# Second-half type one-hots kept in DRAM after the first relational layer of a graph network kernel

## The chip, the cores and the metric

The kernel runs on one core of a Trainium2 chip. Its engines are TensorE (PE, with its weight loads shown apart as PEld), VectorE (DVE), ScalarE (ACT), GpSimd (POOL) and SyncE (SP), which issues nearly all DMAs. The metric is the time of one execution on the device in microseconds (us). The kernel before takes 5825.34 us (median of 2 runs, 5824.2 and 5826.49).

## The reference, cut to what matters

A graph of 3125 nodes and 100000 edges goes through two blocks. The first has three message passing layers. The second, which the change touches, has three relational layers: the source rows of the edges are summed by destination and by one of four edge types, divided by their counts and multiplied by one matrix for each type.

```
def _rgcn_layer(x, W, root, b, src, dst, edge_type, n_nodes):
    R = W.shape[0]
    seg = edge_type * n_nodes + dst
    msgs = x[src]
    agg = jax.ops.segment_sum(msgs, seg, num_segments=R * n_nodes)
    cnt = jax.ops.segment_sum(jnp.ones(seg.shape, x.dtype), seg, num_segments=R * n_nodes)
    agg = (agg / jnp.maximum(cnt, 1.0)[:, None]).reshape(R, n_nodes, -1)
    return x @ root + b + jnp.einsum('rni,rio->no', agg, W)
```

The edges and their types are the same in all three layers; only the node rows change.

## The kernel before, in words

The edges are sorted once into tiles of 128. Eight tiles are a group (one step), and a relational layer goes through NG = 148 groups. Layers 0 to 2 in the code are the message passing layers, 3 to 5 the relational ones (LAYERS = 3; the text calls them layers 3, 4 and 5). Per group the relational layers do this:

- SP loads the gather one-hots of the group from DRAM (`load_hots`, L476, 512 KB) into one of four buffers `ohT`. They were made and stored in layer 0.
- PE gathers the source rows: two matmuls per tile (`gather_tile`, L987 and L988).
- ACT casts the gathered rows, half a group at a time, from PSUM to SBUF (`keep_gathered`, L750).
- DVE makes the type one-hots: per tile one `tensor_scalar` of 128x512 that compares the numbers 0 to 511 with type times 128 plus place (`type_hots`, L1405; the first half of the group is tiles 0 to 3, the second tiles 4 to 7). They lie in one of four buffers `oh4`.
- PE sums by place and type, two groups behind the gather: four matmuls for each of four types in each half (`sum_relation`, L1026). In the order of PE's queue the two matmuls of one gather tile are followed by four of the sums, eight times per group; the text calls such a unit of six matmuls a tile unit.
- ACT copies the sums of each half out of PSUM (`keep_sums`, L758). The copy of the first half waits until POOL has added the group two before it (`added`).
- DVE joins the three parts of the sums in two additions (`join_parts`, L1416, the first waits for ACT's copy of the second half), and POOL adds the joined sums of both halves into the accumulator (L623, two additions; the first waits for the second join).

DVE's order in its loop is: first join of group g-4, first half of the hots of g, second join of g-4, second half of the hots of g. The order on each queue is that of the code; there is no scheduler. `summed`, `gathered`, `oh_made`, `acc_read`, `parts_joined` and `added` are the semaphores between the engines. After the last group of a layer PE turns and multiplies the sums by the weights (`relate`, counted by `rel_mm`), with two buffers `agg_t` that lie over the first of the `oh4` buffers.

Of the kernel before, what the change touches and what calls it, by code (L numbers as in the profile page):

```python
# [9 lines left out]
BF16 = mybir.dt.bfloat16  # L10
# [4 lines left out]
P = 128  # L15
# [3 lines left out]
GT = 8  # L19
HT = 4  # L20
# [7 lines left out]
def gnn_kernel(nc, x, src, dst, edge_attr, edge_type, W1e, b1e, W2e, b2e, W1n, b1n, W2n, b2n,  # L28
# [3 lines left out]
    R = rel_w[0].shape[0]  # L32
# [10 lines left out]
    NG = -(-((E + KEYS * (P - 1)) // P + NB * (HT - 1)) // GT)  # L43
    NG += -NG % 4
    NT = NG * GT
    QUADS = NG // 4
# [3 lines left out]
    CH = -(-NB // 4)  # L50
    ROOTS = -(-NB // 8)
    LAYERS = 3
# [9 lines left out]
    offs_d = nc.dram_tensor("offs_d", [1, NTP], I32, kind="Internal").ap()  # L62
    rows_d = nc.dram_tensor("rows_d", [2, NTP, P], BF16, kind="Internal").ap()
    hots_d = nc.dram_tensor("hots_d", [NG, P, 3 * GT * P], BF16, kind="Internal").ap()
    hots_by_group = hots_d.rearrange("g p w -> p g w")
    recs_by_group = recs.rearrange("(g p j) w -> p g (j w)", p=P, j=GT)
    rows_by_group = rows_d[:, 0:NT, :].rearrange("m (g j) p -> m g (j p)", j=GT)
# [4 lines left out]
    with ExitStack() as ctx:  # L72
# [6 lines left out]
        def sem(name):  # L79
            return ctx.enter_context(nc.semaphore(name))  # L80
# [134 lines left out]
        msum, left, parts = [], [], []  # L215
# [20 lines left out]
        oh4, gb, part_sum, agg_t = [], [], [], []  # L236
# [121 lines left out]
        rows_loaded = [sem(f"rows_loaded{s}") for s in range(4)]  # L358
        hots_stored = [sem(f"hots_stored{s}") for s in range(4)]
        hots_loaded = [sem(f"hots_loaded{s}") for s in range(4)]  # L360
        ohT_made = sem("ohT_made")
        rows_go = sem("rows_go")
        recs_go = sem("recs_go")
# [22 lines left out]
        def done(n):  # L386

            return n + 1 + PRE
# [4 lines left out]
        def half(l, g, h):  # L393
            return LAYERS * NG + rel_half(l, g, h)
# [4 lines left out]
        def _(sp):  # L399
# [99 lines left out]
            for u in range(4):  # L499
                sp.wait_ge(hots_stored[u], 16 + 16 * QUADS)  # L500
            sp.wait_ge(types_made, done(NG - 1))
            for l in range(1, 2 * LAYERS):
                if l == LAYERS:
                    sp.wait_ge(turned, done(LAYERS * NG - 1))
                with sp.Fori(0, QUADS) as i:
                    for u in range(4):
                        load_hots(l, 4 * i + u, u)
                        if l < LAYERS:
                            load_records(l, 4 * i + u, u)
            sp.wait_ge(normed, 2)  # L510
            sp.dma_start(out[0:(NB - 1) * P, :].rearrange("(b p) f -> p b f", p=P),
                         hn[:, 0:NB - 1, :]).then_inc(stored, 16)
# [116 lines left out]
        def _(act):  # L629
# [75 lines left out]
            for l in range(2 * LAYERS):  # L705
# [89 lines left out]
                if l < LAYERS:  # L795
                    for c in range(CH):
                        w = P * len(chunk(c))
                        act.wait_ge(mean_turned, CH * l + c + 1)
                        act.copy(mean_t[:, 512 * c:512 * c + w], work[c % 2][0:HID + 1, 0:w]).then_inc(mean_t_out, 1)
                    for c in range(CH):  # L800
                        w = P * len(chunk(c))
                        act.wait_ge(agg_mm, CH * l + c + 1)
                        act.copy(cat[HID:P, 512 * c:512 * c + w], work[2 + c % 2][HID:P, 0:w]).then_inc(agg_out, 1)
                    for c in range(CH):
                        w = P * len(chunk(c))
                        act.wait_ge(hidden_mm, CH * l + c + 1)
                        act.activation(hidden[:, 512 * c:512 * c + w], work[c % 2][0:HID, 0:w], ACT.Silu,
                                       bias=b1n_c[:, 0:1]).then_inc(hidden_out, 1)
                else:
                    for c in range(CH):  # L810
                        n = len(chunk(c))
                        act.wait_ge(agg_turned, CH * k + c + 1)
                        for a in range(0, 2 * n, 4):
                            b = min(a + 4, 2 * n)
                            ins = act.copy(agg_t[c % 2].rearrange("p b m n -> p (b m n)")[:, a * P:b * P],
                                           accp[c % 2][:, a * P:b * P])
                        ins.then_inc(agg_t_out, 1)
# [5 lines left out]
        def _(pe):  # L823
# [100 lines left out]
            for l in range(2 * LAYERS):  # L924
# [89 lines left out]
                                        start=j % HT == 0, stop=j % HT == HT - 1)  # L1014
                    ins.then_inc(summed, 1)

                def sum_relation(g, u, j, l=l):

                    h, r = divmod(j, R)
                    if j == 0:  # L1020
                        pe.wait_ge(oh_made, done(g + (l - LAYERS) * NG))
                        pe.wait_ge(gat_read, done(2 * (l * NG + g) + 1))
                    if r == 0:
                        pe.wait_ge(acc_read, done(half(l, g, h) - 2))
                    for t in range(HT * h, HT * h + HT):
                        ins = pe.matmul(accp[h][:, 256 * r:256 * r + K3], oh4[u][:, t, r * P:(r + 1) * P],  # L1026
                                        gb[u][:, t, :], start=t % HT == 0, stop=t % HT == HT - 1)
                    if r == R - 1:
                        ins.then_inc(summed, 1)

                def stage(g, u, i, at=None, last=False, l=l):

                    known = isinstance(g, int)
                    gathers = not known or g < NG
                    rows, dst_rows = None, None
                    if gathers:
                        rows, dst_rows = at if at else rows_of(u, False)
                        gather_ready(g, u, i)
                    if l < LAYERS:
                        if gathers:  # L1040
                            for j in range(GT):
                                gather_tile(g, u, j, rows, dst_rows)
                            turn_dst_hots(g, u)
                            load_places(g + 1, u + 1)
                        if not known or g >= LAG:
                            sum_messages(g - LAG, (u + 4 - LAG) % 4)
                    else:
                        adds = not known or g >= 2
                        for j in range(GT):
                            if gathers:  # L1050
                                gather_tile(g, u, j, rows, dst_rows)
                            if adds:
                                sum_relation(g - 2, (u + 2) % 4, j)
                            if j == 3 and gathers:
                                load_places(g + 1, u + 1)
                    return rows_of(u + 1, True) if gathers and not last else None
# [69 lines left out]
        def _(dve):  # L1126
# [205 lines left out]
            for l in range(2 * LAYERS):  # L1332
# [68 lines left out]
                def type_hots(g, u, h, l=l):  # L1401
                    if h == 0:
                        dve.wait_ge(summed, done(half(l, g - 4, 1)))
                    for j in range(HT * h, HT * h + HT):
                        ins = dve.tensor_scalar(oh4[u][:, j, :], iota_s[:],  # L1405
                                                meta_t[:, bass.ds(GT * g + j, 1), PT - HID], None, ALU.is_equal)
                    if h == 1:
                        ins.then_inc(oh_made, 1)

                def join_parts(g, u, m, l=l):  # L1410
# [8 lines left out]
                if l == 0:  # L1419
                    transposed_hots(0, 0, 0)  # L1420
                    for g in range(4):
                        transposed_hots(g + 1, (g + 1) % 4, 0)
                        messages(g, g, 0)
                    with dve.Fori(1, QUADS - 1) as i:
                        for u in range(4):
                            transposed_hots(4 * i + u + 1, u + 1, i)
                            messages(4 * i + u, u, i)
                    for g in range(NG - 4, NG):
                        if g < NG - 1:
                            transposed_hots(g + 1, (g + 1) % 4, 0)  # L1430
                        messages(g, g % 4, 0)
                elif l < LAYERS:
                    for g in range(4):
                        messages(g, g, 0)
                    with dve.Fori(1, QUADS) as i:
                        for u in range(4):
                            messages(4 * i + u, u, i)
                    what_is_left(NG - 1, 3)
                else:
                    def hots_and_parts(g, u, parts=True):  # L1440
                        for h in range(2):
                            if parts:
                                join_parts(g - 4, u, h + 1)
                            type_hots(g, u, h)

                    for g in range(4):
                        hots_and_parts(g, g, False)
                    with dve.Fori(1, QUADS) as i:
                        for u in range(4):
                            hots_and_parts(4 * i + u, u)  # L1450
                    for g in range(NG - 4, NG):
                        for h in range(2):
                            join_parts(g, g % 4, h + 1)
# [63 lines left out]
```

## Time and profile before

| | |
|---|---|
| median of the runs | 5825.34 us |
| the profiled execution / its span | 5822.01 us / 5820.3 us |
| busy in the span: PE, PEld, DVE | 78%, 66%, 74% |
| busy in the span: ACT, POOL | 50%, 54% |
| DMA in the span | 905.20 MB, mean 156 GB/s |
| share of the chain that ended last: DVE joins L1416, DVE hots L1405 | 12%, 11% |

The relational layers are the last third of the span, from about 3690 us to 5750 us. The averages of the table mix them with layers that have other limits, so the rows below are taken from stretches inside them.

### The profile page before, as it was taken

How to read it: one execution, taken by the hardware profiler on the slowest of the kernel's cores; microseconds unless marked ns; L12 is line 12 of the kernel's file. 1: busy time of each engine (PE TensorE's matmuls, PEld its weight loads, DVE VectorE, ACT ScalarE, POOL GpSimd, SP SyncE). 2: the span in 40 equal slices, each digit the busy share in tenths (PEclk: the TensorE clock that was granted, in tenths of full speed). 3: DMA queues.
4: the chain of work that ended last, by engine and by line, in shares of the span. 5: the costliest groups of instructions: out<-in, count | busy, mean ns of one | idle time of the engine just before them, and what ended most of it. 6: DMA issues, size and time to landing. Idle time of an engine off the chain costs nothing.

```text
span 5820.3 us, 159662 instructions
## 1 busy us (share of the span) xinstructions
PE 4527.6 (78%) x44470; PEld 3835.9 (66%) x44471; DVE 4312.5 (74%) x9971; ACT 2918.4 (50%) x4551; POOL 3162.9 (54%) x4371
## 2 busy tenths in 40 slices
PE   3666666660577776888878887899999999999998
PEld 2444444440456554777757776699988999889997
DVE  6444444440799996777757776799988999699996
ACT  1111111112455554676756766566655666466663
POOL 1777777770577775666646666233332333233332
PEclk9995555555899998999999999899998999899997
DMA  8111111117899995777747776233322333233331
GB/s 308 29 29 29 29 29 29 29 28 249 296 302 304 303 303 181 248 253 252 250 166 251 254 251 227 78 121 123 123 90 94 121 121 122 76 112 120 122 123 49
DMA packets 336337, 905.20 MB, mean 156 GB/s; under 512 B 69006, under 2 KB 81634, under 8 KB 336281
## 3 DMA queue, kind: packets, MB, share of 16 engines
q1 hardware_dynamic: 295222, 875.81, 45.4%
q0 software_dynamic: 38400, 28.13, 2.7%
q10 hardware_dynamic: 2658, 0.51, 0.0%
q8 instruction: 36, 0.59, 0.0%
q14 instruction: 21, 0.16, 0.0%
HBM read 717.13 MB, written 186.28 MB: 155 GB/s over the span
## 4 chain that ended last, share of the span: by engine, by line
DVE 25%; PE 23%; POOL 22%; issue 19%; DMA 4%; another core or an unknown queue 2%; ACT 2%; DVEq 2%; POOLq 2%; SPq 0%; ACTq 0%
POOL recs L538 14%; DVE arena L1416 12%; DVE arena L1405 11%; PE gat L987 5%; PE sums L1013 4%; PE gat L988 4%; PE gat L990 3%; POOL arena L558 3%; DMA arena<-recs 2%; PE sums L999 2%; ACT arena L734 2%; PE gat L1107 1%; DMA recs<-arena 1%; POOL arena L573 1%
## 5 line engine op out<-in xcount | busy, mean ns | idle before, releaser
L987 PE MATMUL gat<-table,arena 128*128 x7104 | 1769.8, 249 | 354.7 <-DVE arena L1389 170.5
L1026 PE MATMUL sums<-arena 128*128 128x192 bf16 x14208 | 1752.9, 247 | 54.3 <-ACT arena L758 46.4
L988 PE MATMUL gat<-table,arena 128*128 x7104 | 1766.0, 249 | 0.0
L623 POOL TENSOR_TENSOR arena<-arena 128x256 f32 x888 | 741.1, 835 | 1204.0 <-DVE arena L1416 1124.8
L1026 PEld LDWEIGHTS sums<-arena 128*128 128x128 bf16 x14208 | 1192.8, 98 | 150.3 <-ACT arena L758 142.1
L1405 DVE TENSOR_SCALAR arena<-iota_s,meta_t 128x512 bf16<-128x512 int16 x3552 | 1204.6, 398 | 0.0
L538 POOL DMA_INDIRECT recs<-arena x800 | 951.3, 1189 | 368.7 <-issue 368.7
L987 PEld LDWEIGHTS gat<-table,arena 128*128 128x128 bf16 x7104 | 696.1, 98 | 515.6 <-issue 281.6
L758 ACT COPY arena<-sums 128x768 f32<-128x768 f32 x888 | 717.5, 808 | 408.2 <-POOL arena L623 407.8
L990 PE MATMUL gat<-table,arena 128*128 x3552 | 885.0, 249 | 0.0
L1416 DVE TENSOR_TENSOR arena<-arena 128x512 f32<-128x512 f32 x888 | 835.2, 941 | 26.9 <-ACT arena L758 26.2
L750 ACT CAST arena<-gat 128x768 bf16<-128x768 f32 x888 | 711.9, 802 | 190.0 <-PE gat L988 189.7
L1389 DVE TENSOR_TENSOR arena<-arena,gat 128x256 f32<-128x256 f32 x1776 | 751.1, 423 | 61.0
L561 POOL TENSOR_TENSOR arena<-arena 128x512 bf16<-128x512 f32 x444 | 494.3, 1113 | 491.3 <-ACT arena L734 491.3
L988 PEld LDWEIGHTS gat<-table,arena 128*128 128x128 bf16 x7104 | 698.3, 98 | 33.4
L720 ACT COPY arena<-sums 128x1024 bf16<-128x1024 bf16 x444 | 447.9, 1009 | 408.4 <-PE sums L999 408.4
L1385 DVE TENSOR_TENSOR arena<-gat,arena 128x256 f32<-128x256 f32 x888 | 372.3, 419 | 305.4 <-PE gat L990 305.3
L868 PE MATMUL gat<-arena 25*125 25x39 bf16 x800 | 231.9, 290 | 408.2 <-DVE arena L1226 408.2
L683 ACT COPY arena<-gat 25x1000 bf16<-25x1000 bf16 x100 | 98.3, 983 | 834.6 <-PE gat L842 813.9
L1013 PE MATMUL sums<-arena 128*128 128x192 bf16 (+1 forms) x3552 | 374.9, 247 | 134.7 <-issue 66.9
L734 ACT CAST arena<-arena 128x512 bf16<-128x512 f32 x444 | 276.1, 622 | 326.0 <-POOL arena L558 324.3
L868 PEld LDWEIGHTS gat<-arena 25*125 25x125 bf16 x800 | 141.4, 177 | 451.4 <-DVE arena L1226 435.2
(184 smaller groups left out, 6124.8 us busy)
## 6 DMA issues: line engine op xcount, KB each, us to landing
arena<-hots_d SPq DMA_DIRECT2D x296, 768.0 KB, 4.4
arena<-hots_d SPq DMA_DIRECT2D x444, 512.0 KB, 3.5
arena<-recs SPq DMA_DIRECT2D x592, 272.0 KB, 3.6
hots_d<-arena SPq DMA_DIRECT2D x148, 768.0 KB, 6.7
arena<-rows_d SPq DMA_DIRECT2D x148, 512.0 KB, 8.7
recs<-arena SPq DMA_DIRECT2D x1, 40256.0 KB, 111.2
recs<-arena POOLq DMA_INDIRECT x800, 2.9
arena<-in_edge_attr_dram SPq DMA_DIRECT2D x100, 62.5 KB
```

The costliest lines, as they stand in the source:

```text
L538: pool.indirect_dma_start(recs, bass.IndirectOffsetOnAxis(ap=addr_out[s][:, j:j + 1].bitcast(U32), axis=0), rec_out[s][:, j, :], None).the ...
L623: pool.tensor_tensor(at, at, part[:, h, :, 0, :], ALU.add).then_inc(part_step if h == 0 else added, 1)
L750: act.copy(gb[u % 4][:, 4 * h:4 * h + 4, :], gat[:, 1024 * h:1024 * h + 1024].rearrange("p (j w) -> p j w", j=4) [:, :, 0:K3]).then_inc(ga ...
L758: act.copy(part_sum[u % 2][:, h, :, :, :].rearrange("p r m f -> p r (m f)"), accp[h].rearrange("p (r w) -> p r w", r=R)[:, :, 0:K3]).then_ ...
L987: pe.matmul(at, ohT[u][:, 0, tile], rows[j][0], start=True, stop=False)
L988: ins = pe.matmul(at, ohT[u][:, 1, tile], rows[j][1], start=False, stop=l >= LAYERS)
L990: ins = pe.matmul(at, ohT[u][:, 2, tile], dst_rows[j // HT], start=False, stop=True)
L1013: ins = pe.matmul(accp[u % 2][:, at:at + w], oh[u][:, j, :], parts[u][:, j, 0:w], start=j % HT == 0, stop=j % HT == HT - 1)
L1026: ins = pe.matmul(accp[h][:, 256 * r:256 * r + K3], oh4[u][:, t, r * P:(r + 1) * P], gb[u][:, t, :], start=t % HT == 0, stop=t % HT == HT - 1)
L1389: ins = dve.tensor_tensor(z[s][:, tiles, :], z[s][:, tiles, :], found_parts[:, tiles, m * HID:(m + 1) * HID], ALU.add)
L1405: ins = dve.tensor_scalar(oh4[u][:, j, :], iota_s[:], meta_t[:, bass.ds(GT * g + j, 1), PT - HID], None, ALU.is_equal)
L1416: dve.tensor_tensor(part[:, :, 0, :], part[:, :, 0, :], part[:, :, m, :], ALU.add).then_inc(parts_joined, 1)
```

## The change

In layer 3 each group's second half of the type one-hots is made as before and then also stored to a new DRAM tensor `types_d` (512 KB per group, 148 groups). DVE waits, before it writes a buffer again, until the store of the group four before has landed. In layers 4 and 5 DVE makes only the first half; SP loads the second half from `types_d`, two groups behind its loads of the gather hots, and PE waits for that load before the second half of the sums. SP's queue in layer 3 has one store per group behind the load of the gather hots three groups ahead. ACT, once, waits for the stores of the buffer under `agg_t`, and SP waits for `rel_mm` before the first load of layers 4 and 5. The first four groups of each layer and its last ones are written out apart from the loop.

The core of the diff:

```
+            def store_types(g, u):
+                sp.wait_ge(oh_made, done(g))
+                sp.dma_start(types_by_group[:, bass.ds(g, 1), :].rearrange("p a w -> p (a w)"),
+                             oh4[u][:, HT:GT, :].rearrange("p j w -> p (j w)")).then_inc(types_stored[u], 16)
+            def load_types(l, g, u):
+                sp.wait_ge(summed, done(half(l, g - 4, 1)))
+                sp.dma_start(oh4[u][:, HT:GT, :].rearrange("p j w -> p (j w)"),
+                             types_by_group[:, bass.ds(g, 1), :].rearrange("p a w -> p (a w)")
+                             ).then_inc(types_loaded[u], 16)
...
+                def types(g, u, l=l):
+                    if l > LAYERS and isinstance(g, int) and g == 0:
+                        sp.wait_ge(rel_mm, CH * (l - LAYERS))
+                    if l == LAYERS:
+                        store_types(g, u)
+                    else:
+                        load_types(l, g, u)
+                late = 3 if l == LAYERS else 2
+                for g in range(4):
+                    load_hots(l, g, g)
+                    if g >= late:
+                        types(g - late, g - late)
+                with sp.Fori(1, QUADS) as i:
                     for u in range(4):
                         load_hots(l, 4 * i + u, u)
+                        types(4 * i + u - late, (u + 4 - late) % 4)
+                for g in range(NG - late, NG):
+                    types(g, g % 4)
+                if l == LAYERS:
+                    for u in range(4):
+                        sp.wait_ge(types_stored[u], 16 * QUADS)
...
+                    if k == 0:
+                        act.wait_ge(types_stored[0], 16 * QUADS)
...
+                    if l > LAYERS:
+                        turn = g // 4 + 1 if isinstance(g, int) else i + (0 if u >= 2 else 1)
+                        pe.wait_ge(types_loaded[u], 16 * (QUADS * (l - LAYERS - 1)) + 16 * turn)
...
+                    if j == R:
+                        types_ready(g, u, i)
...
-                    if h == 1:
+                    if h == 1 or l > LAYERS:
                         ins.then_inc(oh_made, 1)
...
-                            type_hots(g, u, h)
+                            if l == LAYERS or h == 0:
+                                type_hots(g, u, h)
...
+                            if l == LAYERS:
+                                dve.wait_ge(types_stored[u], 16 * i)
                             hots_and_parts(4 * i + u, u)
```

DVE's queue in the loop of layer 4, from the wait of the second join of one group to the first join of the next; `oh4`, the sums' parts and `ohT` all lie in the tensor `arena`. Before:

```order
L1414 REGISTER_ALU
L1416 TENSOR_TENSOR arena<-arena 128x8x64 [waits parts_joined]
L1405 ISA
L1405 TENSOR_SCALAR arena<-iota_s,meta_t 128x512
L1405 ISA
L1405 TENSOR_SCALAR arena<-iota_s,meta_t 128x512
L1405 ISA
L1405 TENSOR_SCALAR arena<-iota_s,meta_t 128x512
L1405 ISA
L1405 TENSOR_SCALAR arena<-iota_s,meta_t 128x512
L1412 ISA
L1416 TENSOR_TENSOR arena<-arena 128x8x64 [waits acc_read]
```

The same place in the changed kernel:

```order
L1463 REGISTER_ALU
L1465 TENSOR_TENSOR arena<-arena 128x8x64 [waits parts_joined]
L1461 ISA
L1465 TENSOR_TENSOR arena<-arena 128x8x64 [waits acc_read]
L1454 ISA [waits summed]
```

Four one-hots and the register instructions ahead of them are gone, and the two joins stand next to each other.

SP's queue in the loop of layer 4 in the changed kernel, one group; before, only the rows with `hots_d` and their waits stood there:

```order
L480 ISA [waits gathered]
L480 DMA arena<-hots_d 128x2048
L512 ISA
L513 ISA [waits summed]
L513 DMA arena<-types_d 128x2048
L478 ISA
```

Each load of types stands directly behind a load of gather hots of the same size, and between two of those.

PE's queue in the same loop at the first sum of a second half, in the changed kernel:

```order
L1028 MATMUL gat<-table,arena 128x192 [waits gat_read]
L1029 MATMUL gat<-table,arena 128x192
L1073 REGISTER_ALU [waits types_loaded3]
L1075 MATMUL sums<-arena 128x192 [waits acc_read]
L1075 MATMUL sums<-arena 128x192 x3
```

The register instruction stood there before too (without the wait), so the new wait adds no row here; at another of the four places of the loop one register instruction is added.

## Rows read from the trace of the kernel before

**Rows 1.** Windows of layers 3 and 4: PE, PEld, DVE, ACT, POOL busy (instructions), clock, DMA.
```profile
4000.00:4200.00 200.00, 193.71 (x2229) 180.36 (x2227) 200.00 (x465) 139.24 (x186) 76.65 (x93) 1.00 0.37 121
4600.00:4800.00 200.00, 193.75 (x2232) 180.72 (x2231) 200.00 (x465) 138.90 (x185) 78.56 (x94) 1.00 0.37 122
```

**Rows 2.** Waits of 4600 to 5000: who waited for whom, us, times, longest.
```profile
ACT arena L758 <- POOL arena L623: 88.4, 93, 1.0
...
PEld sums L1026 <- ACT arena L758: 31.9, 93, 0.4
...
PEld gat L987 <- issue: 6.5, 23, 0.3
```

**Rows 3.** Timeline of layer 4, one step: start, length, engine, line, count, idle before.
```profile
4603.41 0.82 ACT L758 COPY arena<-sums 128x768 f32<-128x768 f32 x1
4603.43 0.68 DVE L1416 TENSOR_TENSOR arena<-arena 128x512 f32<-128x512 f32 x1
...
4604.03 1.60 DVE L1405 TENSOR_SCALAR arena<-iota_s,meta_t 128x512 bf16<-128x512 int16 x4
...
4604.36 0.85 POOL L623 TENSOR_TENSOR arena<-arena 128x256 f32 x1 [2.46 <-DVE arena L1416]
...
4605.40 0.82 POOL L623 TENSOR_TENSOR arena<-arena 128x256 f32 x1 [0.18 <-POOL arena L623]
4605.56 1.21 DVE L1416 TENSOR_TENSOR arena<-arena 128x512 f32<-128x512 f32 x1
...
4606.34 0.80 ACT L758 COPY arena<-sums 128x768 f32<-128x768 f32 x1 [0.96 <-POOL arena L623]
...
4606.69 1.13 DVE L1405 TENSOR_SCALAR arena<-iota_s,meta_t 128x512 bf16<-128x512 int16 x4
...
4607.74 0.68 DVE L1416 TENSOR_TENSOR arena<-arena 128x512 f32<-128x512 f32 x1
```

**Rows 4.** The same timeline, PE: the first sum of a step, tile units 1 and 7.
```profile
4607.23 0.28 PEld L1026 LDWEIGHTS sums<-arena 128*128 128x128 bf16 x4 [0.21 <-ACT arena L758]
...
4607.58 0.25 PE L987 MATMUL gat<-table,arena 128*128 x1
...
4610.55 0.25 PE L987 MATMUL gat<-table,arena 128*128 x1
```

**Rows 5.** Timeline of the end of layer 4, where no hots are left.
```profile
5034.37 0.73 POOL L623 TENSOR_TENSOR arena<-arena 128x256 f32 x1 [1.53 <-DVE arena L1416]
5035.20 1.82 DVE L1416 TENSOR_TENSOR arena<-arena 128x512 f32<-128x512 f32 x2 [1.08 <-ACT arena L758]
5035.28 1.20 POOL L623 TENSOR_TENSOR arena<-arena 128x256 f32 x1 [0.18 <-POOL arena L623]
```

**Rows 6.** DMA issues of the whole span: count, KB each, median us to landing.
```profile
arena<-hots_d SPq DMA_DIRECT2D x444, 512.0 KB, 3.5
...
hots_d<-arena SPq DMA_DIRECT2D x148, 768.0 KB, 6.7
```

**Rows 7.** Windows of layers 0 and 2, columns as in the first group.
```profile
1900.00:2100.00 200.00, 141.95 (x1530) 118.03 (x1527) 193.78 (x383) 113.21 (x193) 154.49 (x305) 0.98 0.94 303
2400.00:2800.00 400.00, 333.11 (x3798) 288.03 (x3796) 291.61 (x665) 279.80 (x473) 271.03 (x474) 1.00 0.74 252
```

**Rows 8.** Timeline of layer 2, PE: gathers of two neighbouring tiles, three matmuls each.
```profile
2602.16 0.25 PE L987 MATMUL gat<-table,arena 128*128 x1
...
2602.41 0.25 PE L987 MATMUL gat<-table,arena 128*128 x1
```

**Rows 9.** Timeline between layers 3 and 4: the last output addition of layer 3.
```profile
4389.53 0.23 DVE L1484 TENSOR_TENSOR nodes<-gat,b_rel 128x64 f32<-128x64 f32 x1 [1.24 <-PE gat L1107]
```

**Rows 10.** Timelines of layer 4: POOL's first add and its last beside hots.
```profile
4414.78 0.85 POOL L623 TENSOR_TENSOR arena<-arena 128x256 f32 x1 [18.51 <-DVE arena L1416]
...
5030.99 0.86 POOL L623 TENSOR_TENSOR arena<-arena 128x256 f32 x1 [2.46 <-DVE arena L1416]
```

**Rows 11.** The line of the hots, its register instructions: ns min/median/max, first and last start.
```profile
L1405 DVEq FUSED_REGOPS  x3456: 80/80/110, 3703.1 to 5736.2; - x192
```

More of the change, by code:

```diff
@@ L64, in gnn_kernel @@
     hots_d = nc.dram_tensor("hots_d", [NG, P, 3 * GT * P], BF16, kind="Internal").ap()
+    types_d = nc.dram_tensor("types_d", [NG, P, HT * R * P], BF16, kind="Internal").ap()
+    types_by_group = types_d.rearrange("g p w -> p g w")
     hots_by_group = hots_d.rearrange("g p w -> p g w")
@@ L360, in gnn_kernel @@
         hots_loaded = [sem(f"hots_loaded{s}") for s in range(4)]
+        types_stored = [sem(f"types_stored{s}") for s in range(4)]
+        types_loaded = [sem(f"types_loaded{s}") for s in range(4)]
         ohT_made = sem("ohT_made")
@@ L504, in _ @@
                     sp.wait_ge(turned, done(LAYERS * NG - 1))
-                with sp.Fori(0, QUADS) as i:
+                if l < LAYERS:
+                    with sp.Fori(0, QUADS) as i:
+                        for u in range(4):
+                            load_hots(l, 4 * i + u, u)
+                            load_records(l, 4 * i + u, u)
+                    continue
+                def types(g, u, l=l):
[11 more added lines that the diff above has]
+                with sp.Fori(1, QUADS) as i:
                     for u in range(4):
                         load_hots(l, 4 * i + u, u)
-                        if l < LAYERS:
-                            load_records(l, 4 * i + u, u)
+                        types(4 * i + u - late, (u + 4 - late) % 4)
+                for g in range(NG - late, NG):
+                    types(g, g % 4)
+                if l == LAYERS:
+                    for u in range(4):
+                        sp.wait_ge(types_stored[u], 16 * QUADS)
             sp.wait_ge(normed, 2)
@@ L1015, in sum_messages, with types_ready, sum_relation @@
                     ins.then_inc(summed, 1)
[L1017 removed]
+                def types_ready(g, u, i, l=l):
+                    if l > LAYERS:
+                        turn = g // 4 + 1 if isinstance(g, int) else i + (0 if u >= 2 else 1)
+                        pe.wait_ge(types_loaded[u], 16 * (QUADS * (l - LAYERS - 1)) + 16 * turn)
+                def sum_relation(g, u, j, i, l=l):
                     h, r = divmod(j, R)
@@ L1052, in stage @@
                             if adds:
-                                sum_relation(g - 2, (u + 2) % 4, j)
+                                sum_relation(g - 2, (u + 2) % 4, j, i)
                             if j == 3 and gathers:
@@ L1439, in _, with hots_and_parts @@
                 else:
-                    def hots_and_parts(g, u, parts=True):
+                    def hots_and_parts(g, u, parts=True, l=l):
                         for h in range(2):
```

## The prediction

> **What bounds the kernel now.** I read the windows first. Inside layers 3 and 4 DVE is busy in every microsecond, PE in 97%, at a granted clock of 1.00, that is 2.4 GHz [rows 1]. So DVE sets the step or stands in the ring that sets it. The waits come next [rows 2]: per step (93 of them in 400 us, 4.3 us each) ACT's copy of the first-half sums waits 0.95 us for POOL (88.4 / 93), and behind it PE's weight load for the first sum waits 0.34 us for that copy (31.9 / 93). Apart from 0.28 us at the branch of its loop (6.5 / 23) these are PE's only stalls of size. The timeline shows what POOL is late for [rows 3]. From one second join to the next it is 4607.74 - 4603.43 = 4.31 us, the step. ACT's copy of the second half ends at 4604.23, so the first join could start then, but DVE makes the second half of the hots until 4605.6, and the join enters while POOL's second add runs. That add ends at 4606.22, the join at 4606.77, 0.55 later, after 1.21 us instead of 0.68. Then come the first half of the hots, the second join, and 0.25 us behind it POOL (4604.36 against 4603.43 + 0.68).
>
> PE alone would be faster. Six tile units take 4610.55 - 4607.58 = 2.97 us [rows 4], 0.495 each; eight are 3.96 us, and a quarter of 0.28 for the loop makes 4.03 us. That is the floor of a step in layers 4 and 5 after the change.
>
> **The change part by part.**
>
> *Hots removed in layers 4 and 5.* Four per step. They cover 1.60 us in [rows 3], partly beside POOL; the four of the first half, with POOL at rest, cover 1.13 and take 1.05 to the next instruction (4606.69 to 4607.74). DVE's work falls to two joins at 0.60 from start to start (4603.43 to 4604.03) and 1.05 of hots, 2.25 us without interference: no longer a bound. The stall of ACT then goes: the first join starts with ACT's copy at 4604.23 + 0.1 instead of 4605.56, and everything behind it, POOL included, is about 1.2 us earlier, more than the 0.95 us that ACT waits. Next in line is PE's own 4.03. Gain per step 4.31 - 4.03 = 0.28 us. Steps: POOL's first add beside hots in layer 4 starts at 4414.78, its last at 5030.99 [rows 10]; 616.2 / 4.31 = 143. Layer 5 has the same loop. 286 x 0.28 = 80.1 us. At each layer's end the last joins are also earlier by about those 1.2 us, 2.4 in both. Upper bound of the gain: PE loses all of its 0.34 us, 286 x 0.34 = 97. Lower bound: the rivals below.
>
> *Loads of types in layers 4 and 5.* 296 of 512 KB, the size of the loads of gather hots that land after 3.5 us [rows 6]. SP issues one when the stage four before its use has ended, and PE wants it in the middle of the stage: 3.5 steps, 14 us, against 3.5 us, or 7 behind the other load. SP's queue: the load of gather hots ahead of it waits for the gather of the same stage, the one behind it for a later stage, so neither is held. Bytes: today 512 KB per step are a DMA share of 0.37 [rows 1], 0.37 x 4.31 = 1.6 us; two are 3.2 us of a 4.03 us step, a share of 0.79. Layer 2 runs at 0.74 and 252 GB/s, layer 0 at 0.94 and 303 [rows 7]. I take nothing; the upper price is a rival. Nor does more traffic slow PE by itself: in layer 2, at 252 GB/s, three gathers still take 0.25 us [rows 8], 0.083 each like the sums and gathers here (0.495 / 6).
>
> *The wait for rel_mm.* The first load of a layer waits for the end of `relate`. The last output of layer 3 is added at 4389.53 [rows 9]; POOL's first add starts at 4414.78, and the two joins, four hots and one copy that lie between group 0's sums and it are about 3.5 us. So the load has some 20 us where it needs 3.5 to 7: nothing. The load of gather hots for group 3, queued behind it on SP, lands by the same 4400.
>
> *PE's wait for types.* It sits on instructions that are there, plus one per four groups. Price if bare: 72 x 0.08 = 6 us over both layers (with [rows 11], DVE's register instructions, as nearest row); PE's own rows show even tile units across such instructions, so I take 0.
>
> *Layer 3.* All eight hots stay, so its step stays at 4.31. The store of group g is issued when its hots end, and DVE needs it three of its turns later, 12.9 us. A store of 768 KB in layer 0 landed after 6.7 us [rows 6]; the load of 512 KB took 3.5. Both are below 12.9. On SP the next load of gather hots wants the end of the same stage, later than the store's issue. DVE gets one more instruction per four groups at most 36 x 0.08 = 2.9 us [rows 11]; these run on the sequencer while the last hot still runs, so I take 0 and keep 2.9 as an end. ACT's and SP's waits for the stores fall in the pause between layers.
>
> **The sum.** Against the profiled execution, 5822.0: 5822.0 - 80.1 - 2.4 = 5739.5. That execution is 3.3 us below the median of the runs, 5825.3, so I say 5741 for the median.
>
> **The rivals.**
>
> *DVE and POOL still take turns.* A join that enters while POOL adds ends 0.55 us after the add [rows 3]; if the next first join always meets the second add, a ring remains: 0.55 to the end of the join, 1.90 on to POOL (hots and second join to 4607.74 + 0.68, then 0.25: 4608.67, less 4606.77), then two adds of 0.73 and the pause of 0.18 as without hots [rows 5], together 4.09 us. Today's 4.31 is this ring with adds of 0.85 and 0.82. For it: in PE's rhythm the next copy would come just before the second add ends. Against it: at the layer's end the join at 5035.20 came in the pause between the adds and the second add took the wait (1.20 us) [rows 5], so a ring that falls behind by one pause can jump ahead, and ACT's reserve covers that shift. Time: 0.22 x 286 + 2.4 = 65 gained, 5760.
>
> The Trainium skill, "SBUF — State Buffer", section "Who interferes with whom", calls this an exclusive lock: VectorE instructions with two SBUF inputs, or in a two-port mode, and GpSimd instructions hold a shared port pair for a whole instruction and the other blocks fully. The blocked join above agrees. By the lock alone, taken always in the bad order, the sum would be 5760; the rows of the layer's end speak for the better order.
>
> *The DMAs bound the step.* If two loads per step move no faster than layer 2's 252 GB/s, 1.049 MB take 4.16 us: gain 0.15 x 286 + 2.4 = 45, 5780. Against it: layer 0 moves 303 GB/s [rows 7], 3.46 us, below PE's floor.
>
> *The stores hold layer 3 (slower).* A store that lands after L us makes the step (L + 4.31) / 4, since DVE repeats a buffer every four turns; it counts from L = 12.9. The gain elsewhere is eaten at 82 / 148 = 0.56 us per step, L = 15.1; 2% slower (5942, another 117 us) needs 199 / 148 = 1.35 us per step, L = 18.3. The known store took 6.7 us at a DMA share of 0.94; layer 3 would have about 0.75. Time if L were 18.3: 5942.
>
> *Nothing moves.* Another wait of the same size on PE or ACT appears, step 4.31: 5822 to 5826. The hots themselves are certainly gone, as DVE's queue shows; only their time could be refilled.
>
> **How the numbers follow.** PE's floor 0.58 (5733 to 5748), turns 0.17, DMA 0.10, nothing moves 0.07, slower through the stores or an unlisted wait 0.05, a step below PE's floor 0.03. Predicted: 5741. Range: the low end is a gain of 97 + 2.4 on 5822, 5723, and 3 us for run to run, 5720; the high end is the DMA rival and the 2.9 us of layer 3 with a little spread, 5785. That leaves out the last three cases, 0.15. A change of 2%, 116 us, is about what a measurement of this kernel can tell from no change. Faster by over 2% (below 5709) would need 0.40 us per step and PE's floor allows 0.34: 0.04 with the tails. Slower by over 2%: 0.04. Within 2%: 0.92.
>
> **What would show it.** Right: in layers 4 and 5 a step of about 4.03, ACT's wait for POOL nearly gone, PE idle only at its branch, DVE idle about a third of the time and waiting for ACT's copy, DMA share near 0.8, no wait of PE for a load; in layer 3 a step of 4.31 and no wait of DVE for a store. The turns would show as ACT still waiting for POOL at a step near 4.09, joins of about 1.2 us in each step; the DMA rival as PE waiting for `arena<-types_d` or `arena<-hots_d` with landings over 12 us; the stores as DVE idle in layer 3. The prediction is wrong if PE's step without stalls is not 3.96 plus the branch, or if landings grow by four times under the doubled traffic.

## The result and the profile after

The changed kernel takes 5758.85 us (median of 2 runs, 5758.67 to 5759.03) against 5825.34 us before: a ratio of 0.9886 with the interval [0.9843, 0.9928], 66.5 us. Its profiled execution took 5759.03 us (span 5757.3 us). The prediction said 5741 with a range of 5720 to 5785, and a change within 2%.

The windows of the changed kernel come first (PE, PEld, DVE, ACT, POOL busy with their instructions, granted clock, DMA share, GB/s), of layers 3, 4 and 5:

```profile
4000.00:4200.00 200.00, 193.52 (x2227) 180.24 (x2226) 200.00 (x466) 139.80 (x187) 76.33 (x92) 1.00 0.68 244
4500.00:4700.00 200.00, 200.00 (x2392) 195.04 (x2391) 138.53 (x299) 150.44 (x200) 85.42 (x100) 1.00 0.74 261
5300.00:5400.00 100.00, 99.61 (x1185) 96.68 (x1183) 66.94 (x146) 73.74 (x99) 37.76 (x50) 1.00 0.72 257
```

Beside [rows 1], layer 3 is as it was, at twice the traffic. In layer 4 the two engines have changed places: PE is busy in all of 200 us, DVE in 138.5 of them (69%), and POOL makes 100 adds where it made 94.

The waits of the changed kernel in layer 4 (4500 to 4900) answer to [rows 2]:

```profile
POOL arena L662 <- DVE arena L1465: 213.0, 100, 2.5
DVE arena L1465 <- ACT arena L797: 122.3, 99, 1.4
ACT arena L789 <- PE gat L1029: 95.7, 199, 0.8
...
PEld sums L1075 <- issue: 5.3, 25, 0.2
PEld gat L1028 <- issue: 1.0, 6, 0.2
ACT arena L797 <- POOL arena L662: 0.2, 1, 0.2
```

ACT waited 88.4 us for POOL there, PE 31.9 us for ACT. What is left of the first is 0.2 us, of the second no line at all. DVE now waits for ACT (122.3) and ACT for PE (95.7), which waits for nothing but its own loop. In layer 3 the waits are those of before (3800 to 4200):

```profile
ACT arena L797 <- POOL arena L662: 88.4, 93, 1.0
...
PEld sums L1075 <- ACT arena L797: 32.1, 93, 0.4
```

The timeline of layer 4 shows how DVE and POOL meet now (start, length, engine, line, count, idle before, what ended it); it answers to [rows 3]:

```profile
4702.32 0.72 POOL L662 TENSOR_TENSOR arena<-arena 128x256 f32 x1 [1.79 <-DVE arena L1465]
...
4703.22 0.69 DVE L1465 TENSOR_TENSOR arena<-arena 128x512 f32<-128x512 f32 x1 [1.15 <-ACT arena L797]
4703.22 1.27 POOL L662 TENSOR_TENSOR arena<-arena 128x256 f32 x1 [0.18 <-POOL arena L662]
...
4703.82 1.61 DVE L1454 TENSOR_SCALAR arena<-iota_s,meta_t 128x512 bf16<-128x512 int16 x4
...
4707.19 0.73 POOL L662 TENSOR_TENSOR arena<-arena 128x256 f32 x1 [0.18 <-POOL arena L662]
...
4707.43 1.04 DVE L1465 TENSOR_TENSOR arena<-arena 128x512 f32<-128x512 f32 x1 [1.40 <-ACT arena L797]
```

The two still take turns. In one step the join came in POOL's pause, and the add took 1.27 us; in the next the add came first, and the join took 1.04 us and ended at 4708.47, 0.55 behind the add's end at 4707.92. But whichever has to wait, no copy of ACT is held up by it.

The DMA issues of the page of the changed kernel (count, KB each, us from issue to landing) answer to [rows 6]:

```profile
arena<-hots_d SPq DMA_DIRECT2D x444, 512.0 KB, 3.6
...
arena<-types_d SPq DMA_DIRECT2D x296, 512.0 KB, 4.3
hots_d<-arena SPq DMA_DIRECT2D x148, 768.0 KB, 6.5
...
types_d<-arena SPq DMA_DIRECT2D x148, 512.0 KB, 2.8
```

The following table is worked out from the traces of this kernel and of the experiments below, in us: the time from the first gather of a layer to its last (for layer 0 also the time of the first ten steps), and when layer 3 begins. It is the ground for most of what follows.

| kernel (profiled execution) | layer 0, ten steps | layer 0 | layer 3 begins | layer 3 | layer 4 | layer 5 |
|---|---|---|---|---|---|---|
| before | 49.5 | 770.4 | 3691.1 | 632.6 | 633.4 | 633.4 |
| before, again (e5) | 50.0 | 770.9 | 3695.7 | 633.2 | 633.2 | 633.2 |
| changed | 60.0 | 779.2 | 3702.7 | 633.4 | 594.0 | 599.7 |
| changed, again (e1) | 55.6 | 776.3 | 3701.3 | 633.3 | 594.5 | 599.6 |
| changed, third (e9) | 50.0 | 771.0 | 3700.3 | 633.6 | 594.7 | 599.7 |
| no traffic (e2) | 58.7 | 777.8 | 3705.4 | 633.2 | 594.1 | 595.1 |
| stores alone (e3) | 57.1 | 779.4 | 3709.0 | 632.3 | 633.3 | 633.3 |
| shared register (e4) | 50.9 | 771.8 | 3692.2 | 633.0 | 593.5 | 595.2 |
| larger loads (e6) | 48.3 | 769.2 | 3694.0 | 633.6 | 593.3 | 600.1 |
| eight groups (e7) | 58.4 | 780.3 | 3706.8 | 633.4 | 589.5 | 590.1 |
| eight groups (e10) | 48.6 | 769.5 | 3696.2 | 633.3 | 589.7 | 588.6 |
| hots together (e8) | 59.3 | 841.8 | 3765.9 | 657.7 | 657.9 | 657.8 |

So layer 4 gained 39.4 us (40.0 were expected), layer 5 only 33.7, and layer 3 began 11.6 us later, in code that the change does not touch. Two questions follow: why the layers with the same loop differ, and where the 11.6 us come from.

### The profile page after: what moved, and what is told of

Its sections match the earlier page's. It is cut to its first block, busy times and chain, and to the rows that moved or that the text cites. A ratio compares the mean times of both kernels' runs of the same rounds, so it can differ in the third digit from the quotient of the medians.

```text
span 5757.3 us, 159181 instructions
## 1 busy us (share of the span) xinstructions
PE 4508.2 (78%) x44470; PEld 3859.6 (67%) x44471; DVE 3855.0 (67%) x8787; ACT 2922.1 (51%) x4551; POOL 3145.0 (55%) x4371
## 4 chain that ended last, share of the span: by engine, by line
PE 44%; POOL 22%; issue 14%; DVE 10%; DMA 4%; another core or an unknown queue 2%; ACT 2%; POOLq 2%; DVEq 1%; SPq 0%; ACTq 0%
POOL recs L577 15%; PE sums L1075 14%; PE gat L1028 8%; PE gat L1029 7%; PE sums L1054 4%; DVE arena L1465 4%; DVE arena L1454 4%; PE gat L1031 4%; POOL arena L597 3%; DMA arena<-recs 2%; PE sums L1040 2%; ACT arena L773 2%; PE gat L1156 1%; DMA recs<-arena 1%
## 5 line engine op out<-in xcount | busy, mean ns | idle before, releaser
L662 POOL TENSOR_TENSOR arena<-arena 128x256 f32 x888 | 719.0, 810 | 1151.5 <-DVE arena L1465 1072.3
L1075 PEld LDWEIGHTS sums<-arena 128*128 128x128 bf16 x14208 | 1205.0, 98 | 71.3 <-ACT arena L797 47.4
L1465 DVE TENSOR_TENSOR arena<-arena 128x512 f32<-128x512 f32 x888 | 766.7, 863 | 408.6 <-ACT arena L797 408.1
L1454 DVE TENSOR_SCALAR arena<-iota_s,meta_t 128x512 bf16<-128x512 int16 x2368 | 773.4, 386 | 0.0
```

Source lines behind the costliest of these rows:

```text
L662: pool.tensor_tensor(at, at, part[:, h, :, 0, :], ALU.add).then_inc(part_step if h == 0 else added, 1)
L1454: ins = dve.tensor_scalar(oh4[u][:, j, :], iota_s[:], meta_t[:, bass.ds(GT * g + j, 1), PT - HID], None, ALU.is_equal)
L1465: dve.tensor_tensor(part[:, :, 0, :], part[:, :, 0, :], part[:, :, m, :], ALU.add).then_inc(parts_joined, 1)
```

## The experiments

The kernel before, run beside these, had medians of 5826.48 (13 runs, for e1 to e4), 5826.79 (7 runs, for e5 to e7) and 5826.50 (8 runs, for e8 to e10).

**The changed kernel again.** No edit.

> The changed kernel once more. In its first profile the gathers of layer 0, which the change does not touch, last 779.2 us where the kernel before has 770.4, while layers 4 and 5 last 594.0 and 599.7 instead of 633.4 each. Theory A (layer 0 varies from run to run): layer 0 comes out anywhere from 770 to 780 here, layers 4 and 5 again 594 and 600 within 1 us, the ratio to the kernel before stays between 0.984 and 0.990. Theory B (the new DRAM tensor or the longer program slows layer 0 for good): layer 0 is 779 again within 1 us and the ratio is 0.9885 within 0.001.

5758.11 us (5750.37 to 5763.56, 4 runs), 0.9883 [0.9867, 0.9899]. The 594.5 and 599.6 of layers 4 and 5 repeat to 0.5 us. Layer 3 begins late again (3701.3), with a layer 0 of 776.3, within Theory A's range and outside Theory B's 779.

**No traffic.** Stores, loads and the waits for them are left out; the hots of the second half are made for the first four groups of layers 4 and 5 only.

```
-                if l < LAYERS:
+                if True:
                     with sp.Fori(0, QUADS) as i:
...
-                    if j == R:
-                        types_ready(g, u, i)
...
-                            if l == LAYERS or h == 0:
+                            if l == LAYERS or h == 0 or isinstance(g, int):
                                 type_hots(g, u, h)
...
-                            if l == LAYERS:
-                                dve.wait_ge(types_stored[u], 16 * i)
```

> No stores in layer 3 and no loads of types in layers 4 and 5, DVE makes the second half of the hots there only for the first four groups and PE sums with what these four buffers hold, so the sums of the later groups are left out of the right answer. Theory A (the traffic is free, PE's own pace sets the step): layers 4 and 5 last 594 to 600 us as in the changed kernel, layer 3 633, the total is that of the changed kernel within 6 us. Rival (the loads cost PE or the ring time): layers 4 and 5 are shorter by 0.05 us or more per step, 7 us or more per layer. On layer 0: 770 to 780 under run to run variation, 770 if the stores or loads themselves were behind its 779, 779 if it is the declared tensor.

5754.28 us (5743.52 to 5769.52), 0.9879 [0.9857, 0.9900]. Layer 4 takes 594.1 against 594.0 with all the traffic, layer 3 633.2 against 633.4: stores and loads cost nothing. Layer 5 takes 595.1 instead of 599.7. That belongs to the traffic or to PE's wait for types, whose register instruction is gone here too; e4 and e6 part them.

**The stores alone.** Layer 3 as changed, layers 4 and 5 as before.

```
-                if l < LAYERS:
+                if l != LAYERS:
...
-                            if l == LAYERS or h == 0:
-                                type_hots(g, u, h)
+                            type_hots(g, u, h)
```

> The stores of layer 3 and the waits for them alone; layers 4 and 5 as before, with all eight hots and no loads. Theory A: the stores are hidden, layer 3 lasts 633 within 1 us, layers 4 and 5 633.4 each, the total is that of the kernel before within 3 us plus what layer 0 does, ratio 0.999 to 1.002. Rival (stores hold DVE): layer 3 is longer, step above 4.31. If the tensor in DRAM slows layer 0, layer 0 is 779 and the ratio is 1.0015 or more.

5832.91 us (5824.35 to 5888.08, 10 runs), 1.0018 [0.9997, 1.0040]. Layer 3 takes 632.3 us, with the stores and DVE's waits for them, against 632.6 and 633.2 without: free. The median is 6.4 us above the kernel before, with an interval that takes in 1. The profiled execution (5839.55) was a long one, and its excess lies ahead of layer 3, which began 17.9 us later than in the kernel before: 7.7 us ahead of the first gather of layer 0, 9.0 in layer 0, the rest between. The mark of the theory that the DRAM tensor slows layer 0 (779 there, a ratio of 1.0015 or more) came out here too; what refutes that theory is e4, e6 and e9, which have the tensor and a layer 0 of 769.2 to 771.8.

**One register for two waits.** The semaphores of the types are counted up once ahead, so that PE's waits for gather hots and for types want the same number, and one register serves both.

```
+        AHEAD = [16 * QUADS * LAYERS + (16 if u >= 2 else 0) for u in range(4)]
...
-                        turn = g // 4 + 1 if isinstance(g, int) else i + (0 if u >= 2 else 1)
-                        pe.wait_ge(types_loaded[u], 16 * (QUADS * (l - LAYERS - 1)) + 16 * turn)
+                        if isinstance(g, int):
+                            pe.wait_ge(types_loaded[u], AHEAD[u] + 16 * (QUADS * (l - LAYERS - 1)) + 16 * (g // 4 + 1))
+                        else:
+                            pe.wait_ge(types_loaded[u], 16 * (QUADS * (l - 1) + 1) + 16 * i)
...
+            for u in range(4):
+                dve.sem_inc(types_loaded[u], AHEAD[u])
```

> The changed kernel with PE's wait for types compared against the register that its wait for the gather hots already holds (the semaphores start at a value that makes both thresholds equal), so that three register instructions go from PE's loops in layers 4 and 5, one of them at the first of the four groups of the loop of layer 5. Theory A (PE's loop start costs what its sequencer has to do there): layer 5's loop falls from 16.25 us per four groups to the 16.10 of layer 4, layer 5 lasts 594 instead of 599.7, the total is 5 to 6 us below the changed kernel. Rival (layer 5's longer loop start has another cause, such as where its code lies): layer 5 stays at 599 to 600.

5741.93 us (5740.44 to 5746.27), 0.9857 [0.9841, 0.9874]. Layer 5 falls by 4.4 us to 595.2, where 594 was expected. What PE executed for the wait in the changed kernel is shown by the instructions of its line (engine, operation, count, ns min/median/max, first and last start):

```profile
L1062 PEldq FUSED_REGOPS  x72: 42/44/46, 4433.9 to 5671.6; - x72
L1062 PEldq ALU_OP  x36: 32/32/32, 5094.9 to 5663.8; - x36
```

The first kind runs once per four groups in both layers, the second only from 5094.9 on, in layer 5: there the wait's number is the loop's counter plus a constant that layer 4 does not have. In PE's timeline of the changed kernel, one turn of layer 4 and then one of layer 5 (an execution of four groups, from the first sum of its second group to that of the next turn's):

```profile
4702.22 0.28 PEld L1075 LDWEIGHTS sums<-arena 128*128 128x128 bf16 x4 [0.21 <-issue]
...
4718.33 0.28 PEld L1075 LDWEIGHTS sums<-arena 128*128 128x128 bf16 x4 [0.21 <-issue]
...
5438.58 0.10 PEld L1028 LDWEIGHTS gat<-table,arena 128*128 128x128 bf16 x1 [0.27 <-issue]
5438.94 0.28 PEld L1075 LDWEIGHTS sums<-arena 128*128 128x128 bf16 x4 [0.25 <-issue]
...
5454.83 0.10 PEld L1028 LDWEIGHTS gat<-table,arena 128*128 128x128 bf16 x1 [0.27 <-issue]
5455.19 0.28 PEld L1075 LDWEIGHTS sums<-arena 128*128 128x128 bf16 x4 [0.25 <-issue]
```

Layer 4 takes 16.11 us per turn, 4.03 per step; layer 5 16.25, 4.06. With the shared register the same turn of layer 5 is 5454.28 - 5438.19 = 16.09:

```profile
5438.19 0.28 PEld L1078 LDWEIGHTS sums<-arena 128*128 128x128 bf16 x4 [0.21 <-issue]
5454.28 0.28 PEld L1078 LDWEIGHTS sums<-arena 128*128 128x128 bf16 x4 [0.25 <-issue]
```

PE's waits in layer 5 of the changed kernel (5150 to 5550) show the loss at the gather ahead of that sum (`issue` means that nothing else in the profile held it); in the 400 us of layer 4 above, the first of these two lines came to 1.0 us in 6 times:

```profile
PEld gat L1028 <- issue: 6.4, 24, 0.3
PEld sums L1075 <- issue: 6.0, 24, 0.2
```

The median fell by 16.2 us and not by the 5 to 6 expected. Of the other 12 us, 9.1 lie ahead of layer 3 in the two profiled executions: it began at 3692.2 in e4, at 3701.3 in e1. That the register has no part in them is likely, as no edit touches layers 0 to 2, but not shown.

**The kernel before again**, for its layer 0. No edit.

> The kernel before once more, for its profile: how much does layer 0, which no edit touches, vary? In five profiles so far its first ten steps take 49.5 us (the kernel before), 60.0, 55.6, 58.7, 57.1 and 50.9 (changed kernels) and all later stretches agree. Theory A (its start varies from run to run): 50 to 60 us for these ten steps here too. Rival (longer programs or one more DRAM tensor slow the start): 49.5 within 1 us.

5824.51 us; layers 3 to 5 repeat at 633.2, and the first ten steps of layer 0 at 50.0. That is the rival's 49.5 within 1 us and also the edge of Theory A, so this run does not decide; e4 and e6 (longer programs with the tensor, 50.9 and 48.3) and e9 do, against the rival.

**Larger loads.** The gather hots of layers 4 and 5 are loaded with all three parts, 768 KB where 512 are used, 1.31 MB per step in place of 1.05.

```
-                m = 3 if l < LAYERS else 2
+                m = 2 if l == LAYERS else 3
```

> The changed kernel with 768 KB instead of 512 KB of gather hots loaded per step in layers 4 and 5 (the last third is not used there): 1.31 MB per step with the types instead of 1.05. Theory A (the DMA ceiling is the 303 GB/s that layer 0 sustains): a step wants 4.33 us, layers 4 and 5 last 630 to 645 us instead of 594 and 600 and PE waits for loads. Rival (the engines have more to give, as the 376 GB/s of the first 30 us of layer 0 suggests: 3.5 us per step): layers 4 and 5 stay at 594 and 600.

5750.12 us (5747.56 to 5752.07), 0.9869 [0.9852, 0.9885]. The window of layer 4 and the DMA issues of this kernel:

```profile
4500.00:4700.00 200.00, 200.00 (x2388) 194.97 (x2387) 138.10 (x299) 150.06 (x200) 84.72 (x100) 1.00 0.91 325
```

```profile
arena<-hots_d SPq DMA_DIRECT2D x592, 768.0 KB, 5.0
arena<-types_d SPq DMA_DIRECT2D x296, 512.0 KB, 6.4
```

The DMAs carry 325 GB/s, PE is still busy in every microsecond, and the layers take 593.3 and 600.1. The theory that 303 GB/s is a ceiling falls. Layer 5's loss has nothing to do with traffic either: with more of it the loss stays, and in e4 the loss goes with the traffic unchanged and the register instruction gone.

**Eight groups in a turn.** e4, and PE's loops of layers 4 and 5 hold eight groups.

```
+                if l > LAYERS:
+                    with pe.Fori(0, QUADS // 2) as i:
+                        at = None
+                        for v in range(8):
+                            at = stage(8 * i + (4 + v), v % 4, (i, v), at, last=v == 7)
+                else:
```

> The shared register, and PE's loops of layers 4 and 5 written out for eight groups instead of four, so that the loop start comes 18 times instead of 36 times per layer. Theory A (the loop start costs 0.24 to 0.26 us each time, all that is left above 3.96 per step): layers 4 and 5 last 589 to 591 us instead of 593.5 and 595.2, the total is 8 to 10 us below the four-group version with the shared register apart from what layer 0's start does. Rival (the longer loop costs as much elsewhere, by code that has to be fetched): layers 4 and 5 at 594 or more.

5739.93 us (5738.17 to 5746.35), 0.9849 [0.9833, 0.9866]. The layers take 589.5 and 590.1 us, 4 and 5 us less than in e4: half of the loop starts, 18 per layer, at 0.22 and 0.28 us each. Of PE's waits in layer 4 (4500 to 4900) only 2.7 us at the loop's start are left, in 12 times. The median is only 2.0 us below e4's, where 8 to 10 were expected apart from layer 0; in the profiled execution, the longest of the four, layer 3 began 14.6 us later than in e4's.

**The hots together.** The kernel before, with all eight hots between the first join and the second; no work is added or taken away.

```
+                        if parts:
+                            join_parts(g - 4, u, 1)
                         for h in range(2):
-                            if parts:
-                                join_parts(g - 4, u, h + 1)
                             type_hots(g, u, h)
+                        if parts:
+                            join_parts(g - 4, u, 2)
```

> The kernel before, with the same eight hots and two joins on DVE, but both halves of the hots between the two joins, so that the second half no longer lies beside POOL's adds and POOL starts behind all eight. Theory A (what sets 4.31 us is the ring first join, first-half hots, second join, POOL's adds, first join; DVE's work as such is 3.3 us per step: two joins at 0.60 and eight hots at 0.26): the ring grows by the four hots less what the joins gain by standing next to each other, a step of 4.6 to 5.2 us, layers 3 to 5 of 680 to 760 us each instead of 633. Rival (the sum of DVE's work with its interference sets it, in whatever order): 4.3 us, 633.

The step is 4.475 us and a layer 657.8, 24.5 more than before. (The whole, 5970.23, also has 71 us of layer 0 in it, so it gives no verdict.) The timeline of this kernel in layer 4:

```profile
4702.67 0.68 DVE L1416 TENSOR_TENSOR arena<-arena 128x512 f32<-128x512 f32 x1
...
4703.63 1.24 DVE L1416 TENSOR_TENSOR arena<-arena 128x512 f32<-128x512 f32 x1 [0.29 <-ACT arena L758]
...
4704.80 2.65 DVE L1405 TENSOR_SCALAR arena<-iota_s,meta_t 128x512 bf16<-128x512 int16 x8
...
4705.58 0.80 ACT L758 COPY arena<-sums 128x768 f32<-128x768 f32 x1 [0.83 <-POOL arena L623]
...
4707.37 1.28 DVE L1416 TENSOR_TENSOR arena<-arena 128x512 f32<-128x512 f32 x2
```

DVE now even waits (0.29 us for ACT in every other step; it is busy in 193.60 us of 4600 to 4800, at a clock of 1.00), and yet the step is longer. So the rival, by which the sum of DVE's work sets the step in whatever order (4.31 us), falls: the order in the ring of joins, hots, adds and copies sets it. But the step lies outside the theory's 4.6 to 5.2 as well. The timeline offers a reason: in every other step the two joins stand side by side, as at 4707.37, and no add comes between; that this is the whole difference is not shown.

**The changed kernel a third time**, for its layer 0. No edit.

> The changed kernel a third time. Nine profiles so far: where the granted clock falls back to half in the first 60 us of layer 0, its first ten steps take 55.6 to 60.0 us (four changed programs and the changed kernel twice), where it stays up 48.3 to 50.9 (the kernel before twice, two changed programs). Theory A (this start varies from run to run, whatever the program): runs between 5746 and 5764 us. Rival (the changed kernel's program falls into the slow start nearly always): all runs at 5755 or more.

5757.55 us (5747.74 to 5772.47, 5 runs), 0.9880 [0.9859, 0.9901]. The profiled execution began layer 0 in 50.0 us like the kernel before. The same program therefore begins it fast or slowly, and the rival, all runs at 5755 or more, fell (two of five lie under it). Theory A's 5746 to 5764 missed one of the five, 5772.47. Of the nine profiles that the expectation counts, five began slowly, not six, and the clock does not part them as it says (last section). The fast begin did not make this execution short: layer 3 still began at 3700.3, and the whole took as long as e1's profiled execution (5757.9) with its slow begin.

**Eight groups again.**

> Shared register and eight groups per turn of PE's loop a second time, beside the changed kernel on the same chip: layers 4 and 5 at 589.5 and 590.1 us again, the total 10 us below the changed kernel from these two layers (594.0 + 599.7 against 589.5 + 590.1 is 14), more or less what layer 0's start does.

5741.80 us (5736.98 to 5746.27), 0.9855 [0.9838, 0.9871]. Layers 4 and 5 take 589.7 and 588.6 us, together 16.1 less than in e9, and the medians of the two stand 15.8 apart. With e7 this is the best version found, some 85 us under the kernel before.

## Why the prediction was right, and where a step failed

Prediction and profiled execution stand 5759.0 - 5739.5 = 19.5 us apart. From the table: 11.6 from the time before layer 3, 6.3 from layer 5 (40.0 - 33.7), 0.8 from layer 3, 0.6 from layer 4. That the time lies in the range rests on the mechanism; how near it came to 5741 rests in part on which two executions were compared, as the fourth point shows.

- **What bounds it, and PE as next in line: right.** ACT's wait for POOL and PE's for ACT are gone in layers 4 and 5, a turn of layer 4 gives 4.03 us per step as predicted, and with half of the loop starts (e7) the two layers lose just what these cost. That the order in the ring, not DVE's load alone, held the step, e8 shows, though not at the size that its theory gave.
- **Loads, stores and the wait for `rel_mm` at nothing: right.** The stores land after 2.8 us, where 12.9 would have held layer 3; the loads of types after 4.3, where 14 were to spare; and no wait of PE or DVE for a transfer is among the rows. By e2 and e3 (layer 5 by e2 against e4) the bytes cost under 1 us per layer.
- **"PE's own rows show even tile units across such instructions, so I take 0" is the step that failed.** One register instruction per turn is indeed nearly free (layer 4 takes 594.0 us with it, 594.1 without in e2, 593.5 in e4). Layer 5 has a second, behind the loop's start, in the stretch where PE's sequencer has 39 others to run: 0.13 us per turn, some 4.5 of the 6.3 us that layer 5 lacks. The price written beside the zero, 6 us for both layers, came near by luck: it is 72 instructions at DVE's 0.08, and what cost time were 36 others, in layer 5 alone, at another price.
- **The time ahead of layer 3: not foreseen.** The sum stood on one execution whose layer 3 began at 3691.1, the earliest of the twelve; the others, e8 apart, lie up to 3709.0, in code that none of them touches. Of the 11.6 us here, 2.5 lie ahead of layer 0's first gather, 8.8 in layer 0 and 0.3 behind it. The first ten steps of layer 0 took 48 to 60 us in the twelve, and the changed kernel alone gave 50.0, 55.6 and 60.0. But this begin is not all: in e9 it was fast, and layer 3 still began 9.2 us later than in the kernel before, 7.1 of them ahead of layer 0's first gather (1498.4 against 1491.3). From layer 3's begin to the end of the span the change is worth 2129.2 - 2054.6 = 74.6 us in the first two profiles and 2127.1 - 2055.5 = 71.6 in e5 and e9, where 82.5 were forecast; the medians are 66.5 to 69.0 apart. Whether the changed kernel begins layer 3 later on average, and why, stays open.
- **The 2.4 us at the ends of the layers: not settled.** The last join of layers 4 and 5 ends 9.0 us after the last gather instead of 10.2, as worked out. But the three stretches behind the last gathers of layers 3 to 5 make 227.4 or 227.5 us in the three executions of the changed kernel, and 229.9 and 227.4 in the two of the kernel before, so they differ by as much without the change. The sum stood on the first of these two.
- **The rivals.** The ring that turns at 4.09 us would have given 5760, almost the measured time, but for another reason: its mark, ACT waiting for POOL in each step, is one wait of 0.2 us in 400. Joins and adds do block each other, in either order. The Trainium skill says of this in "SBUF — State Buffer", section "Who interferes with whom", that the order of issue decides who blocks; the two steps in the timeline above, with an add of 1.27 us and a join of 1.04, agree. The DMA rival fell with e6, where the DMAs carried 325 GB/s, so the 252 of layer 2 is no limit of theirs. The stores in layer 3 fell with e3.

## What to carry to other kernels

Taking work off an engine that is always busy is worth what the next engine's own step allows: work that one out from rows without stalls (here it held to 0.01 us per step in layer 4, and layer 5 was 0.03 over it). When the next bound is the engine that runs the loop, its register instructions and branches become visible, so give two waits the same number and put more groups into a turn. The 16 us of e10 against e9 are both together. Before a difference of 10 us is explained by a change, compare the stages that the change doesn't touch, over more than one execution.

## What the runs showed that I had not expected

- **The DMAs carried 325 GB/s with no cost to PE** (layer 4 took 593.3 us in e6, with loads of 768 and 512 KB from one queue, landing after 5.0 and 6.4 us in the median). Layer 0's 303 in [rows 7] was no ceiling.
- **A register instruction of 32 ns cost 0.13 to 0.15 us** in the stretch behind a loop's start, where PE's sequencer runs 39 others one behind another, and another of 42 to 46 ns, further on in the loop, at most 0.02.
- **Layer 0 begins in two ways.** The same window of three executions, the kernel before (e5), the changed kernel, and the changed kernel a third time (e9):

```profile
1490.00:1550.00 60.00, 41.33 (x416) 35.98 (x416) 49.23 (x109) 30.11 (x47) 30.41 (x50) 0.87 0.97 335
```

```profile
1490.00:1550.00 60.00, 42.01 (x348) 36.41 (x349) 42.51 (x97) 26.23 (x41) 26.75 (x43) 0.73 0.96 307
```

```profile
1490.00:1550.00 60.00, 38.90 (x387) 33.92 (x388) 46.63 (x104) 27.25 (x42) 28.14 (x47) 0.81 0.96 326
```

The slow start has fewer matmuls, a lower mean of the granted clock (part of the stretch at 1.2 GHz, the rest at 2.4) and fewer bytes. Over all executions the bytes part the two kinds (304 to 312 GB/s slow, 326 to 350 fast), the clock does not: e9 at 0.81 began fast, e8 at 0.81 slowly. Which comes first is open, and so is what starts it. Behind the first twenty or thirty steps all go alike, at 52.4 to 52.6 us per ten steps, except e8, which stayed at 55 to 60 through the whole layer; its layer 0 is the code of the kernel before, and why is open too. The change's traffic is not the cause: e2 has none and began slowly, e6 has more and began fast.
